# Three bf16 parts in place of one f32 row in both gather-and-aggregate stages of a graph network

**Profiler page.** One profiled execution on the slowest core, in us unless ns is written; L12 is line 12 of the kernel. 1 busy time (PEld: TensorE's weight loads), 2 busy tenths in 40 slices (PEclk: granted clock), 3 DMA queues, 4 the chain that ended last, 5 costly groups with the idle time before them and its releaser, 6 DMA issues. The chain is left out here.

```text
span 4291.8 us, 78919 instructions
## 1 busy us (share of the span) xinstructions
PE 3459.5 (81%) x15687; PEld 2183.7 (51%) x15688; DVE 3149.3 (73%) x6581; ACT 1765.7 (41%) x4270; POOL 1829.3 (43%) x1890
## 2 busy tenths in 40 slices
PE   3999997788888846788888885887878887597997
PEld 2555554444444535555555553654555554497444
DVE  4777776766666563899999998299999998623446
ACT  0777775566666422333333321333333332233232
POOL 1777773577666100645555540255555553000000
PEclk8999999899999978888888887889889898698999
DMA  1444543344444102545444430354444442002662
GB/s 50 160 161 159 164 163 107 111 161 151 151 145 151 66 20 81 160 124 140 122 135 129 133 110 6 112 140 137 127 135 128 130 133 81 29 19 58 153 166 68
DMA packets 244357, 501.67 MB, mean 117 GB/s; under 512 B 113393, under 2 KB 140230, under 8 KB 244102
## 3 DMA queue, kind: packets, MB, share of 16 engines
q0 software_dynamic: 106496, 330.67, 27.2%
q1 hardware_dynamic: 134096, 165.40, 11.8%
q10 hardware_dynamic: 3510, 3.20, 0.2%
HBM read 389.03 MB, written 110.11 MB: 116 GB/s over the span
## 5 line engine op out<-in xcount | busy, mean ns | idle before, releaser
L1330 POOL DMA_INDIRECT rows<-dram_kv,index x832 | 906.4, 1089 | 318.8 <-issue 234.2
L630 PE MATMUL bank<-src_onehot_a,dst_onehot_a 128*128 128x512 fp8e4 (+1 forms) x3640 | 820.7, 361 | 30.1 <-DVE acc L741 25.5
L1389 PE MATMUL bank<-rows,edge_node 128*128 128x264 f32 x1664 | 637.7, 471 | 131.8 <-DVE acc L1556 130.7
L1353 PE MATMUL bank<-queries,node_edge 128*128 x1664 | 612.7, 456 | 48.1 <-DVE s L1474 12.0
L643 PE MATMUL bank<-rows,onehot_a 128*128 128x257 f32 (+1 forms) x1664 | 512.3, 395 | 97.1 <-DVE acc L741 52.6
L741 DVE TENSOR_TENSOR acc<-bank,acc 128x257 f32 (+1 forms) x832 | 351.2, 422 | 260.8 <-issue 141.3
L630 PEld LDWEIGHTS bank<-src_onehot_a,dst_onehot_a 128*128 128x128 bf16 x3640 | 331.4, 99 | 376.2 <-issue 87.2
L606 POOL DMA_INDIRECT rows<-in_x,index x416 | 432.4, 1040 | 159.3 <-issue 116.5
L606 POOL DMA_INDIRECT rows<-dram_x,index x416 | 425.4, 1023 | 158.4 <-issue 114.2
L1389 PEld LDWEIGHTS bank<-rows,edge_node 128*128 128x128 f32 x1664 | 304.5, 218 | 270.3 <-DVE acc L1556 227.1
L643 PEld LDWEIGHTS bank<-rows,onehot_a 128*128 128x128 f32 x1664 | 305.2, 192 | 260.7 <-DVE acc L741 136.6
(11 more groups left out here) (257 smaller groups left out, 4863.2 us busy)
## 6 DMA issues: line engine op xcount, KB each, us to landing
dram_edge_counts<-row_counts SPq DMA_DIRECT2D x104, 800.0 KB
acc<-dram_edge_counts SPq DMA_DIRECT2D x50, 800.0 KB, 4.5
rows<-dram_kv,index POOLq DMA_INDIRECT x832
dram_kv<-kv_out SPq DMA_DIRECT2D x50, 260.0 KB, 2.0
rows<-in_x,index POOLq DMA_INDIRECT x416
rows<-dram_x,index POOLq DMA_INDIRECT x416
dram_x<-x SPq DMA_DIRECT2D x50, 128.0 KB, 1.7
fresh<-dram_segment_bias SPq DMA_DIRECT2D x104, 32.0 KB
```

The costliest lines, as they stand in the source:

```text
L630: mm = pe.matmul(counts(c), dst_onehot[:, ring, n, :], src_onehot[:, ring, n, :].bitcast(F8)[:, edges(c)], start=c in ON_DVE and n == 0, s ...
L1330: pool.indirect_dma_start(t.rows[:, slot, j, :], None, d.kv, bass.IndirectOffsetOnAxis(t.index[:, slot, j:j + 1], 0)).then_inc(gathered[sl ...
L1353: pe.matmul(t.ps[1 + j // 2 % 2][:, j % 2 * D:(j % 2 + 1) * D], onehot_t[:, j // HG, j % HG, :], t.q[:, bass.ds(bin_ * D, D)], start=True, ...
L1389: pe.matmul(t.ps[3 + j % 2][:, 0:W], onehot[:, slot, j, :], t.rows[:, slot, j, 0:W], start=True, stop=True).then_inc(part_done, 1)
```

**Starting point.**

| what | value |
|---|---|
| time, median of 3 runs | 4291.77 us (4291.03 to 4293.66) |
| profiled execution, own time | 4293.57 us |
| its span | 4291.8 us |
| TensorE matmul busy | 3459.5 us (81%) |
| VectorE busy | 3149.3 us (73%) |
| ScalarE busy | 1765.7 us (41%) |
| GpSimd busy | 1829.3 us (43%) |
| mean granted TensorE clock | 0.904 |

**Computes.**

```python
# layer 0
msgs = entity_emb[src_idx]
agg = jax.ops.segment_sum(msgs, dst_idx, num_segments=num_triangles)
counts = jax.ops.segment_sum(jnp.ones((src_idx.shape[0],), dtype=entity_emb.dtype), dst_idx, num_segments=num_triangles)
agg = jnp.where(counts[:, None] > 0, agg / jnp.maximum(counts, 1.0)[:, None], agg)
tri_out = jax.nn.relu(agg @ W.T + b)
...
x = _layernorm(x + _L0_gnn_ref(x, edge_index, 3125, L0_gnn_W, L0_gnn_b), axis=-1)
# layer 1: the same sum over the new x
agg = jax.ops.segment_sum(x[src], dst, num_segments=N)
```

**Change tried.** The node tables that the aggregations gather from hold each f32 value as three bf16 values that add up to it exactly: a high part, the rounded rest, and what is then left. A row grows from 1,024 to 1,536 bytes. A pair becomes three bf16 matmuls (256 or 257 columns, one-hot in bf16) that accumulate into one place of PSUM. In `build_tables` ScalarE and GpSimd split `x` in five pieces and SyncE stores them; in `dense0` they split each finished bin, with a ring of four, and GpSimd's clearing of the accumulator is done bin by bin instead of at the end. The loops of `dense0` for VectorE, ScalarE, TensorE and SyncE are unrolled.

```diff
--- before.py
+++ after.py
@@ -36,6 +36,7 @@
 BIG = 1e30
 LN_EPS = 1e-5
 TILES = 5
+RING = 4
 NG = 2 * NBATCH
 NS = NG * TILES
 HALF = NS // 2
@@ -330,8 +331,17 @@
         src_int = sb("src_int", [P, NS], I32)
         odd = scratch(NS)
         halves = scratch(NP // 2)
+        PIECE = NB // 5
+        x_parts = scratch(2 * PIECE * 3 * D // 2).rearrange("p (a b f) -> p a b f", a=2, b=PIECE)
+        x_rest = scratch(2 * PIECE * D).rearrange("p (a b f) -> p a b f", a=2, b=PIECE)
 
         xloaded = sem("x_loaded")
+        high_ready = sem("high_ready")
+        rest_ready = sem("rest_ready")
+        middle_ready = sem("middle_ready")
+        last_rest_ready = sem("last_rest_ready")
+        low_ready = sem("low_ready")
+        parts_stored = [sem(f"parts_stored{r}") for r in range(2)]
         consts = sem("consts")
         chain = sem("vector_chain")
         pairs_ready = sem("pairs_ready")
@@ -353,17 +363,25 @@
         stored = sem("stored")
         block = ctx.enter_context(nc.Block())
 
+        def x_rows(n):
+            return t.x[:, n * PIECE * D:(n + 1) * PIECE * D].rearrange("p (b f) -> p b f", b=PIECE)
+
         @block.sync
         def _(sp):
             sp.dma_start(t.x[:, :].rearrange("p (b f) -> p b f", b=NB),
                          d.x.rearrange("(b p) f -> p b f", p=P)).then_inc(xloaded, 16)
+            for n in range(5):
+                sp.wait_ge(low_ready, n + 1)
+                sp.dma_start(d.x_parts.rearrange("(b p) f -> p b f", p=P)[:, n * PIECE:(n + 1) * PIECE, :],
+                             x_parts[:, n % 2, :, :]).then_inc(parts_stored[n % 2], 16)
 
             sp.wait_ge(bias_copied, CH)
             for c in range(CH):
                 n = min(P, K - c * P)
                 sp.dma_start(d.bias[c * P * P:(c * P + n) * P].rearrange("(k e) -> k e", e=P),
                              bias_rows[0:n, c, :]).then_inc(stored, 16)
-            sp.wait_ge(xloaded, 16)
+            sp.wait_ge(parts_stored[0], 3 * 16)
+            sp.wait_ge(parts_stored[1], 2 * 16)
             sp.wait_ge(stored, CH * 16)
 
         @block.gpsimd
@@ -382,6 +400,33 @@
             pool.memset(t.real[:, 0, :], 1.0).then_inc(consts, 1)
             pool.affine_select(out=t.real[:, 1, :], in_=t.ones[:, :], compare_op=ALU.is_gt, fill=0.0,
                                base=LAST, pattern=[[0, P]], channel_multiplier=-1).then_inc(consts, 1)
+            for n in range(5):
+                part = x_parts[:, n % 2, :, :].bitcast(BF16)
+                rest = x_rest[:, n % 2, :, :]
+                pool.wait_ge(high_ready, n + 1)
+                if n >= 2:
+                    pool.wait_ge(low_ready, n - 1)
+                pool.tensor_tensor(rest, x_rows(n), part[:, :, 2 * D:3 * D], ALU.subtract).then_inc(rest_ready, 1)
+                pool.wait_ge(middle_ready, n + 1)
+                pool.tensor_tensor(rest, rest, part[:, :, D:2 * D], ALU.subtract).then_inc(last_rest_ready, 1)
+
+        @block.scalar
+        def _(act):
+            act.wait_ge(xloaded, 16)
+            for n in range(6):
+                if n < 5:
+                    part = x_parts[:, n % 2, :, :].bitcast(BF16)
+                    if n >= 2:
+                        act.wait_ge(parts_stored[n % 2], n // 2 * 16)
+                    act.copy(part[:, :, 2 * D:3 * D], x_rows(n)).then_inc(high_ready, 1)
+                if n >= 1:
+                    o = n - 1
+                    part = x_parts[:, o % 2, :, :].bitcast(BF16)
+                    rest = x_rest[:, o % 2, :, :]
+                    act.wait_ge(rest_ready, o + 1)
+                    act.copy(part[:, :, D:2 * D], rest).then_inc(middle_ready, 1)
+                    act.wait_ge(last_rest_ready, o + 1)
+                    act.copy(part[:, :, 0:D], rest).then_inc(low_ready, 1)
 
         @block.vector
         def _(dve):
@@ -493,9 +538,11 @@
                 done(dve.tensor_scalar(t.slot_one[:, at], odd[:, at], float(ONE_HIGH - ONE), float(ONE),
                                        ALU.mult, ALU.add))
                 dve.sem_inc(slot_tables_used, 1)
+            dve.wait_ge(parts_stored[0], 3 * 16)
+            dve.wait_ge(parts_stored[1], 2 * 16)
             for slot in range(SLOTS):
                 for j in range(G):
-                    dve.memset(t.rows[:, slot, j, D:D + 1], 1.0)
+                    dve.memset(t.rows[:, slot, j, :].bitcast(BF16)[:, 3 * D:3 * D + 1], 1.0)
 
         @block.tensor
         def _(pe):
@@ -556,7 +603,7 @@
     HG = G // 2
     with ExitStack() as ctx:
         sem = sem_maker(nc, ctx, phase)
-        onehot = ctx.enter_context(nc.sbuf_tensor(f"onehot_{phase}", [P, 2, HG, P], F32))
+        onehot = ctx.enter_context(nc.sbuf_tensor(f"onehot_{phase}", [P, 2, HG, P], BF16))
         dst_onehot = ctx.enter_context(nc.sbuf_tensor(f"dst_onehot_{phase}", [P, 2, TILES, P], BF16))
         src_onehot = ctx.enter_context(nc.sbuf_tensor(f"src_onehot_{phase}", [P, 2, TILES, NP // 2], U16))
         index_copied = sem("index_copied")
@@ -603,7 +650,7 @@
                 pool.wait_ge(index_copied, i + 1)
                 pool.sem_inc(index_taken, 1)
                 for j in range(G):
-                    pool.indirect_dma_start(t.rows[:, slot, j, 0:width], None, table,
+                    pool.indirect_dma_start(t.rows[:, slot, j, 0:3 * width // 2], None, table,
                                             bass.IndirectOffsetOnAxis(t.index[:, slot, j:j + 1], 0)
                                             ).then_inc(gathered[slot], 16)
             over_batches(pool, step)
@@ -640,8 +687,14 @@
                     two_back(pe, added, k)
                     if j == G - 1:
                         pe.wait_ge(merged, (i + 1) * len(ON_DVE))
-                    pe.matmul(part(j), onehot[:, j // HG, j % HG, :], t.rows[:, slot, j, 0:cols],
-                              start=True, stop=True, skip_group_check=True).then_inc(part_done, 1)
+                    parts = t.rows[:, slot, j, :].bitcast(BF16)
+                    sums = part(j)
+                    pe.matmul(sums, onehot[:, j // HG, j % HG, :], parts[:, 2 * width:2 * width + cols],
+                              start=True, stop=False, skip_group_check=True)
+                    pe.matmul(sums[:, 0:width], onehot[:, j // HG, j % HG, :], parts[:, width:2 * width],
+                              start=False, stop=False, skip_group_check=True)
+                    pe.matmul(sums[:, 0:width], onehot[:, j // HG, j % HG, :], parts[:, 0:width],
+                              start=False, stop=True, skip_group_check=True).then_inc(part_done, 1)
                     if j < 5:
                         count(i, slot, j)
                     if j == G - 2:
@@ -873,7 +926,15 @@
         product_done = sem("product_done")
         biased = sem("biased")
         norm = norm_sems(sem)
-        stored = sem("stored")
+        high_ready = sem("high_ready")
+        rest_ready = sem("rest_ready")
+        middle_ready = sem("middle_ready")
+        last_rest_ready = sem("last_rest_ready")
+        low_ready = sem("low_ready")
+        x1_parts = ctx.enter_context(nc.sbuf_tensor("x1_parts", [P, RING, 3 * D // 2], F32))
+        x1_rest = ctx.enter_context(nc.sbuf_tensor("x1_rest", [P, RING, D], F32))
+        parts = x1_parts[:, :, :].bitcast(BF16)
+        stored = [sem(f"stored{r}") for r in range(RING)]
         block = ctx.enter_context(nc.Block())
 
         @block.vector
@@ -911,12 +972,29 @@
                     norm_apply(dve, t, norm, a, par, t.x[:, bass.ds(a * D, D)])
                 if started(o):
                     norm_moments(dve, t, norm, o, q)
-            over_bins(dve, step, lag=4)
+            for b in range(NB + 4):
+                step(b, b % 2)
 
         @block.gpsimd
         def _(pool):
-            pool.wait_ge(mean_ready, NB)
-            pool.memset(t.acc[:, :], 0.0)
+            def step(b, par):
+                if started(b):
+                    pool.wait_ge(mean_ready, b + 1)
+                    pool.memset(t.acc[:, bass.ds(b * W, W)], 0.0)
+                if started(b, 4):
+                    o = b - 4
+                    pool.wait_ge(high_ready, o + 1)
+                    if o >= RING:
+                        pool.wait_ge(low_ready, o - RING + 1)
+                    pool.tensor_tensor(x1_rest[:, o % RING, :], t.x[:, o * D:(o + 1) * D], parts[:, o % RING, 2 * D:3 * D],
+                                       ALU.subtract).then_inc(rest_ready, 1)
+                if started(b, 5):
+                    o = b - 5
+                    pool.wait_ge(middle_ready, o + 1)
+                    pool.tensor_tensor(x1_rest[:, o % RING, :], x1_rest[:, o % RING, :], parts[:, o % RING, D:2 * D],
+                                       ALU.subtract).then_inc(last_rest_ready, 1)
+            for b in range(NB + 5):
+                step(b, b % 2)
 
         @block.tensor
         def _(pe):
@@ -936,7 +1014,8 @@
```

(34 more changed lines are left out.)

**Effect.** Run time stayed within half a per cent, up by 0.2%.

The changed kernel takes 4298.48 us (median of 20 runs, 4291.42 to 4308.78) against 4290.89 us before (20 runs): a ratio of 1.002, 95% interval 1.0013 to 1.0027. It is slower by 0.2%, where 0.8% faster was forecast. The profiled execution has a span of 4296.7 us against 4291.8.

What follows compares the result with a forecast made beforehand. The prediction took GpSimd to bound the first aggregation and TensorE the second. A gain of 42 us there minus 7 us of costs made about 35 us, so 4256 us, between 4236 and 4286.

Steps and rivals of the forecast that it cites:

- TensorE is the limit: Second aggregation: TensorE, busy 582.17 of 664 us, was said to set the pace, since GpSimd waited 31.9 us for it.
- the 42 us that the bf16 parts were to bring: Second aggregation: gain of about 42 us, from the 31.9 us of waits and some tail, until GpSimd limits too.
- the first aggregation could not use a faster TensorE: First aggregation: GpSimd sets the pace, only 0.6 us of its idle time before gathers waits for TensorE; no gain.
- the size of the saving on TensorE: Both aggregations: three bf16 matmuls cost 0.32 us per pair against 0.43, saving 0.11 per pair, 46 us per aggregation.
- the larger rows: Gathers in both aggregations: rows of 1,536 instead of 1,024 bytes add at most 10 us per aggregation, expected almost nothing.
- the 10 us allowed: Upper limit set per aggregation for the cost of gathering rows of 1,536 bytes; almost nothing was expected.
- runs on idle engines and should hide: Before the first aggregation: splitting x was to cost nothing, give or take 5 us.
- the dense stage between the aggregations: 72 us long: copies and subtractions fit beside VectorE's 56.31 us, but their chain lengthens the end by about 5 us.
- The rival: Both aggregations: TensorE's clock falls from 0.98 towards 0.82, both become TensorE-bound, about 4315 us; chance of slower 0.11.

**Why the prediction was wrong.**

**The cause of the outcome.** The three matmuls do save TensorE 0.10 us per pair, but no stage was waiting for that time. VectorE's loop paced the second aggregation and the gathers paced the first, so the aggregations gained 0.2 us together. The splits added 14.5 us to the table stage, which prepares indices ahead of the first aggregation. The dense stage between the aggregations took 17.3 us more than the same stage with its loops written out and no split (81.8 against 64.5). Most of both comes from GpSimd's subtractions, which held VectorE up: with them alone left out the two stages took 92.7 and 64.4 us instead of 106.1 and 81.8. Writing out the dense stage's loops, also part of the change, took back some 6 us there and about 20 us in the attention layers: the kernel before with that part alone ran 4269.42 us against 4293.59 without it, timed alongside, and the whole change ran 7.6 us longer than the kernel before. The change is thus some 32 us of cost, as much as the two stages lost (14.5 plus 17.3), over 24 us of gain that has nothing to do with bf16.

**The step that failed: "TensorE is the limit" of the second aggregation.** It was read from GpSimd's 31.9 us of waiting for TensorE and from TensorE's busy share. But the engine that is waited for may itself be waiting. With two of a pair's three matmuls left out of the changed kernel the stage took 670.6 us instead of 665.6. With f32 matmuls, as before, and only VectorE's loop written out, it took 624.1 us instead of 666.2; the 42 us that the bf16 parts were to bring were there to be had without them. The size of the gap was read rightly, and the engine behind it wrongly. What holds the stage stands in VectorE's own timeline. Kernel before, at the loop's turn (start us, length us; in brackets idle time and what ended it):

```profile
1195.89 0.35 DVE L729 SCALAR_TENSOR_TENSOR row_counts<-row_counts,keep,bank 128x128 uint16<-128x128 uint16 x1 [0.81 <-PE bank L630]
1200.42 0.42 DVE L741 TENSOR_TENSOR acc<-bank,acc 128x256 f32 x1 [4.19 <-issue]
```

Changed kernel, the same place:

```profile
1118.71 0.35 DVE L782 SCALAR_TENSOR_TENSOR row_counts<-row_counts,keep,bank 128x128 uint16<-128x128 uint16 x1 [0.81 <-PE bank L677]
1123.54 0.42 DVE L794 TENSOR_TENSOR acc<-bank,acc 128x256 f32 x1 [4.49 <-issue]
```

"issue" says that no other engine released it: VectorE stood still 4 to 5 us by itself at each of the ten returns of its loop, which holds four batches. The ten waits are 4.1 to 4.5 us before, 42.6 us together, and the stage fell by 42.1 us where the loop was written out; they are 4.3 to 5.4 us in the changed kernel, 48.2 us together. Taken from the first line's instruction, the last of a batch's merges, to that of the next batch, four batches in the middle of the stage last 11.2, 11.6, 11.6 and 16.8 us before, and 11.2, 11.9, 11.7 and 16.6 us after: 51 us in either kernel. TensorE's waits in that stage, kernel before, told it as well:

```profile
PE bank L643 <- DVE acc L741: 43.1, 27, 3.9
...
PE bank L643 <- DMA rows<-dram_x,index: 11.1, 2, 10.3
```

The largest wait of the engine taken for the limit was for VectorE's add.

**Right: the first aggregation could not use a faster TensorE.** It took 622.2 us before and 622.6 after, with TensorE busy for 519.47 us instead of 566.79; GpSimd's gathers set its pace, as forecast.

**Right: the size of the saving on TensorE** (0.33 us per pair against 0.32 forecast) **and the larger rows**: a gather's issue took 1038 ns against 1040 and 1023. Only between kernels with VectorE's loop written out did bf16 parts cost something, 10.2 us in the second aggregation and 15.0 in the first, more than the 10 us allowed.

**Wrong: splitting x "runs on idle engines and should hide".** GpSimd and ScalarE were idle, but VectorE, which works to the end of the table stage, was not left alone: the same 137 instructions were busy for 55.43 us, and for 41.79 with the subtractions left out, 13.6 of the 14.5 us that the stage lost. VectorE in the kernel before:

```profile
53.41 0.27 DVE L459 TENSOR_SCALAR rows<-iota_k,starts 128x104 f32<-128x104 f32 x1
53.72 0.33 DVE L460 SCALAR_TENSOR_TENSOR rows<-iota_k,group_to,rows 128x104 f32<-128x104 f32 x1
```

The same two instructions in the changed kernel:

```profile
62.92 2.50 DVE L504 TENSOR_SCALAR rows<-iota_k,starts 128x104 f32<-128x104 f32 x1
65.45 2.58 DVE L505 SCALAR_TENSOR_TENSOR rows<-iota_k,group_to,rows 128x104 f32<-128x104 f32 x1
```

and what GpSimd did meanwhile:

```profile
62.46 2.89 POOL L411 TENSOR_TENSOR rows<-rows 128x1280 f32<-128x1280 f32 x1 [5.31 <-ACT rows L427]
65.31 2.60 POOL L409 TENSOR_TENSOR rows<-x,rows 128x1280 f32<-128x1280 f32 x1
```

Each of VectorE's instructions ends where a subtraction of GpSimd ends, to within 0.2 us: 0.27 us of work became 2.50. With the subtractions left out, and all copies and stores kept, the stage ended at 92.7 us instead of 106.1. The Trainium skill, page "SBUF — State Buffer", section "SBUF: two separate sides", says that VectorE and GpSimd share a pair of ports under an exclusive lock held for a whole instruction, which a VectorE instruction takes in a two-port mode or, against a GpSimd instruction that reads SBUF, with two SBUF inputs. By that rule one of them waits the other's instruction out; the trace agrees, with 2.50 us beside a subtraction of 2.89, though it does not show the mode.

**Mis-sized: the dense stage between the aggregations.** The forecast was 5 us for a longer chain at its end; the rest of the split was to fit beside VectorE. The end did grow by 5.0 us: from VectorE's last instruction to the next stage's first index copy 7.7 us passed instead of 2.7. But the stage took 11.2 us more than before, and 17.3 us more than the same stage with written-out loops and no split. The term left out is 12 us: against that stage VectorE was busy for 60.91 us instead of 54.01, and it waited 6.9 us instead of 1.6 for ScalarE's standard deviation. The longer instructions are the same hold-up. The normalization's last VectorE step took 712 ns per bin with the subtractions and 398 without, and the scaling by the degree 480 and 347, which is 11.2 us over 25 bins. Against the kernel before less of it shows, because that kernel had such a hold-up of its own, which the change removed by clearing the accumulator bin by bin. There the same step, 0.40 us long in the bins around it, lasted 5.49 us beside GpSimd's clearing:

```profile
770.01 5.60 POOL L919 MEMSET acc<- 128x6600 f32 x1 [75.79 <-DVE work L904]
770.26 5.49 DVE L841 TENSOR_SCALAR x<-s,mv,rstd 128x256 f32<-128x256 f32 x1
```

So the price of GpSimd's work beside VectorE could be read in the kernel before. The copies and stores were not free either: with the subtractions alone left out the stage took 64.4 us, no less than 64.5, although that hold-up of 5 us was gone.

**The rival did not come.** The way to slower that was named was a lower TensorE clock, once TensorE waits more for gathers. Its granted clock was still 0.98 and 0.96 in the aggregations, on average close to the upper of its two levels, 2.4 GHz. With two of a pair's three matmuls left out it did fall, to 0.95 and 0.92.

**Not foreseen: the attention layers.** They run the same instructions as before and took 21.4 us less. With the dense stage's loops written out and nothing else changed they took 18.5 us less, so a change of the code ahead of them is enough to move them. Writing out VectorE's loops of the aggregations instead, in the kernel before, moved them as well, to 958.5 and 959.1 us. How it does so was not shown.

**What to carry to other kernels.**

An engine that others wait for need not be the limit, because it may itself be waiting: read the waits of the supposed bottleneck before pricing what makes it faster. Before building a cheaper instruction, take work away from that engine or write out the loop of the one it waits for; here either would have shown in one run that the gain lay elsewhere. Work moved to an idle GpSimd is not free while VectorE is on the critical path, and a long GpSimd instruction already in the kernel shows what it costs. Stages that nobody touched can move by 1% when code ahead of them grows, so a result is read stage by stage.

**What the runs showed of the hardware.**

- A loop's turn on VectorE can cost 4.1 to 5.4 us of standing still: in the second aggregation at each of ten turns, in the first, which runs the same loop of the program, never (longest wait of that kind 1.0 us). Moving the loop by 170 instructions left the stalls (4.3 to 5.4 us); writing it out removed them (none above 0.9 us).
- The Trainium skill, page "Runtime: NRT & Kernel Launch", section "Instruction fetch mechanics", says that a taken branch to a target outside the two pages of instructions that an engine holds must wait for the page to be fetched. The stalls at the turn and their absence without a loop agree with that; that a fetch is what VectorE waits for, and why the first aggregation is spared, no run here shows.
- 170 increments of a semaphore on VectorE's queue lengthened a stage by 12.7 us, at least 75 ns each. They began before the weights had come, so each took more: an estimate is 97 ns, if they filled the 16.5 us from the stage's first load to VectorE's first instruction.
- GpSimd subtracted 128x1280 f32 in 2.6 to 3.1 us, and VectorE's f32 instructions stood still for it, one of them (0.27 us of work, 2.50 beside it) with a single input tile. Clearing 128x6600 f32 on GpSimd took 5.60 us and stretched a VectorE step of 0.40 us to 5.49.
